# Edge blocks of 30 chunks, with the counts of a chunk copied to its first node's place among 128 columns

## What was changed

A block has 30 chunks (`KA`), so there are 108 blocks in place of 129. A block's matrix has 128 columns (`D = P`), one for each node from the block's first, and is cleared once at the start. VectorE works out each chunk's place, its first node less the block's first (`places`). ScalarE loads these places into registers and copies one chunk at a time, 5 columns to the chunk's place, each copy after the one before (semaphore `cc`): the last column a chunk writes can be overwritten by its successor, whose first matmul pair already adds what the earlier chunk counted for that node. VectorE builds the columns in five groups of six. In a convolution the product's rows are then nodes already; `sel` and the three placing products give way to one reduction over the three parts, a product with a 0/1 factor per row (`slot`) and one transpose. Four more operations in `ytab` extend the flag to the places. The diff, cut to its core:

```diff
-KA = 25
+KA = 30
 NA = -(-E // (P * KA))
 LA = -(-E // P) - (NA - 1) * KA
 MA = 5 * KA + 1
 W = 5
-D = KA * W
+D = P
 HD = NT // 2 * D
-GN = 4
-GC = KA // GN
-GM = KA - (GN - 1) * GC
-TR = -(-KA // 3)
-RS = GM * ((W + 1) * NT + P)
+GC = 6
+GN = KA // GC
+TR = KA // 3
+TH = TR // 2
...
+                           lambda: nc.gpsimd.tensor_tensor(lo_.rearrange("p (b k) -> p b k", k=KA),
+                                                           df[:, 0:NCA].rearrange("p (b k) -> p b k", k=KA),
+                                                           bc_f(first_of, NA, KA), ALU.subtract),
+                           lambda: nc.gpsimd.tensor_scalar(lo_, lo_, P - W + 0.5, None, ALU.is_gt),
+                           lambda: nc.gpsimd.tensor_tensor(da, da, lo_, ALU.add),
                            lambda: nc.gpsimd.tensor_scalar(da, da, 0.5, None, ALU.is_gt))
                 for g, (t0, n) in enumerate(GRP):
...
+                link(nc.vector.tensor_tensor(width, basef[:, 1:NA + 1], basef[:, 0:NA], ALU.subtract))
+                nc.vector.tensor_scalar(slot[:, :], width, pcol[:, :], None, ALU.is_gt)
                 evac(e, 0, "cv", nc.vector.tensor_copy, range(8, NT - 8))
-                e.wait_ge(sm["fl"], 13)
+                e.wait_ge(sm["fl"], 17)
                 nc.vector.tensor_reduce(cnt, da, AX.X, ALU.add).then_inc(sm["fc"], 1)
...
+            o0, o1 = KA * 65, KA * 65 + KA * P
             oh = big[:, o0:o1].rearrange("p (k n) -> p k n", n=P)
             aj = [Z[:, 0:HD].bitcast(BF16), big[:, o1:o1 + HD].bitcast(BF16)]
-            aw = [a.rearrange("p (c k d) -> p c k d", c=NT, k=KA) for a in aj]
+            aw = [a.rearrange("p (c d) -> p c d", d=D) for a in aj]
             iof = PS[1][:, 0:W * NT]
-            trip = [PT_[:, 1024 + 1536 * q:2560 + 1536 * q].rearrange("p (s x) -> p s x", s=3)[:, :, 0:W * NT].rearrange(
-                "p s (d c) -> p c s d", c=NT) for q in range(2)]
...
+                def places(j):
+                    nc.vector.tensor_tensor(pl[j], mt[j][0:1, 3 * KA:4 * KA], mt[j][0:1, 3 * KA:3 * KA + 1].to_broadcast([1, KA]),
+                                            ALU.subtract).then_inc(sm["pl"], 1)
...
-                    n, c0, c1, c2 = reg(e, b + 1), reg(e, 3 * b), reg(e, 3 * b + 1), reg(e, 3 * b + 2)
+                    n, seen = reg(e, b + 1), [reg(e, TH * b + g) for g in range(GN)]
                     kn = LA if last else KA
-                    if not first:
-                        e.wait_ge(sm["cm0"], c0)
+
+                    def columns(g):
+                        if GC * g < kn:
+                            if g or not first:
+                                e.wait_ge(sm["cm0"], seen[g])
+                            group(j, g, n)
+
                     e.wait_ge(sm["vw"], n)
-                    group(j, 0, n)
+                    columns(0)
                     if not first:
                         e.wait_ge(sm["mul"], b)
                     if not last:
                         prep(b + 1, 1 - j, 16 * (i + 1 + j), reg(e, b + 2))
-                    e.wait_ge(sm["cm0"], c1)
-                    group(j, 1, n)
+                    columns(1)
                     e.wait_ge(sm["pe"], n)
                     nc.vector.tensor_tensor(oh[:, 0:kn, :], bc_t(iof[:, 0:P], kn, P), bc_f(rl[j][:, 0:kn], kn, P), ALU.is_equal)
-                    e.wait_ge(sm["cm2"], c1)
-                    group(j, 2, n)
+                    columns(2)
                     if not first:
                         add(b - 1, 1 - j)
                     if not last:
                         weight(1 - j)
-                    e.wait_ge(sm["cm1"], c2)
-                    group(j, 3, n)
+                        if not first:
+                            e.wait_ge(sm["cc"], reg(e, KA * b))
+                        places(1 - j)
+                    columns(3)
+                    columns(4)
+                    if first:
+                        nc.vector.memset(big[:, o1:o1 + HD], 0.0).then_inc(sm["zj"], 1)
...
+                        if k % 3 == 0 and (t >= 2 or not first):
+                            e.wait_ge(sm["cc"], free[t])
...
-                    done = [reg(e, 3 * b + h) for h in (1, 2, 3)]
+                    kn, first, second, b = LA if at(b, NA - 1) else KA, at(b, 0), at(b, 1), reg(e, b)
+                    ready, copied = [reg(e, TH * b + h + 1) for h in range(TH)], KA * b
+                    if second:
+                        e.wait_ge(sm["zj"], 1)
                     e.wait_ge(sm[f"o{j}"], 16 * i + 16)
-                    for t in range(TL if at(b, NA - 1) else TR):
-                        e.wait_ge(sm[f"cm{t % 3}"], done[t // 3])
-                        m = min(3, KA - 3 * t)
-                        nc.scalar.activation(aw[j][:, :, 3 * t:3 * t + m, :], trip[(j + t) % 2][:, :, 0:m, :],
-                                             ACT.Copy).then_inc(sm[f"av{t % 3}"], 1)
-                short_blocks(e, turn, NA)
+                    e.sem_inc(sm["ro"], 1)
+                    e.wait_ge(sm["pl"], reg(e, b + 1))
+                    e.sem_inc(sm["rp"], 1)
+                    for k in range(kn):
+                        t = k // 3
+                        if k % GC == 0:
+                            v = nc.values_load_multi_w_load_instructions(
+                                pl[j][0:1, k:k + GC], engines=[mybir.EngineType.Activation], min_val=0, max_val=P - W,
+                                skip_runtime_bounds_check_because="the flag sends blocks with other places to the general path")[1]
+                        if k % 3 == 0:
+                            e.wait_ge(sm[f"cm{t % 2}"], ready[t // 2])
+                        if k or not first:
+                            e.wait_ge(sm["cc"], copied + k)
+                        nc.scalar.activation(aw[j][:, :, bass.ds(v[k % GC], W)], bank[3 * (t % 2) + k % 3], ACT.Copy).then_inc(sm["cc"], 1)
...
-                        dst = acc[0:64, bass.ds(at, D)]
+                        dst = acc[0:64, bass.ds(at, P)]
...
-                        t, p = tt[j][0:D, :], tp[j][0:D, :]
                         e.wait_ge(sm["tr"], b + 1)
-                        nc.vector.tensor_scalar(sel[j][0:D, :], io[0:D, 0:D], slot[0:D, bass.ds(b, 1)], None,
-                                                ALU.is_equal).then_inc(sm["ce"], 1)
                         e.wait_ge(sm["fr"], 2 * b + 6)
-                        nc.vector.tensor_copy(t, pa[j][0:D, 0:64]).then_inc(sm["ce"], 1)
-                        for q in (1, 2):
-                            e.wait_ge(sm["ce"], 8 * b + (17 + q))
-                            nc.vector.tensor_tensor(t, t, pa[j][0:D, 64 * q:64 * q + 64], ALU.add).then_inc(sm["ce"], 1)
-                        for q in (0, 1):
-                            e.wait_ge(sm["ce"], 8 * b + (20 + 2 * q))
-                            nc.vector.tensor_copy(p[:, 64 * q:64 * q + 64], t).then_inc(sm["ce"], 1)
-                            e.wait_ge(sm["ce"], 8 * b + (21 + 2 * q))
-                            nc.vector.tensor_tensor(p[:, 128:192] if q else t, t, p[:, 64 * q:64 * q + 64],
-                                                    ALU.subtract).then_inc(sm["ce"], 1)
-
-                    blocks(e, turn, NA)
-                    add(NA - 1, 0)
+                        nc.vector.tensor_reduce(tt[j], pa[j].rearrange("p (s f) -> p f s", s=3), AX.X,
+                                                ALU.add).then_inc(sm["cr"], 1)
+                        e.wait_ge(sm["cr"], b + 1)
+                        nc.vector.tensor_scalar(tt[j], tt[j], slot[:, bass.ds(b, 1)], None, ALU.mult).then_inc(sm["ce"], 1)
...
-                        e.wait_ge(sm["ce"], 8 * b + 24)
+                        e.wait_ge(sm["ce"], b + 3)
                         e.wait_ge(sm["ct"], b + 1)
-                        for q in range(3):
-                            last = nc.tensor.matmul(pt[j], tp[j][0:D, 64 * q:64 * q + 64], sel[j][0:D, :],
-                                                    start=(q == 0), stop=(q == 2))
-                        last.then_inc(sm["tr"], 1)
+                        e.sem_inc(sm["rt"], 1)
+                        nc.tensor.transpose(pt[j], tt[j], idt[:, :]).then_inc(sm["tr"], 1)
...
-                                last = nc.tensor.matmul(pa[j], buf[2 * j + h][:, D * c:D * c + P], wz[:, t, :],
+                                last = nc.tensor.matmul(pa[j], buf[2 * j + h][:, D * c:D * c + D], wz[:, t, :],
```

More of the change, by code:

```diff
@@ L37 @@
 W = 5
-D = KA * W
+D = P
 HD = NT // 2 * D
-GN = 4
-GC = KA // GN
-GM = KA - (GN - 1) * GC
-TR = -(-KA // 3)
-RS = GM * ((W + 1) * NT + P)
+GC = 6
+GN = KA // GC
+TR = KA // 3
+TH = TR // 2
+RS = GC * ((W + 1) * NT + P)
 PC_N = 7
@@ L65, in build @@
         Ad = dram("Ad", (NP + P, P))
-        Aj = [dram(f"Aj{j}", (NA // 2 + 1, P, 2 * HD), BF16) for j in range(2)]
+        Aj = [dram(f"Aj{j}", (NA // 2, P, 2 * HD), BF16) for j in range(2)]
         idt = sb("idt", [P, P])
@@ L130, in edge_phase, with pairs @@
```

(121 more changed lines are left out.)

27 lines of the change are left out of this document (10 added, 17 removed).

## The program it belongs to

```python
# layer 0: a weight matrix per edge type
W = jnp.einsum('rb,bio->rio', comp, basis)
msg = node_feats[src] * norm
s = jax.ops.segment_sum(msg, etype * N + dst, num_segments=R * N).reshape(R, N, -1)
h = relu(jnp.einsum('rni,rio->no', s, W) + bias)
...
# layer 1: two graph convolutions, norm = dinv[src] * dinv[dst]
h1 = relu(segment_sum((x @ W1)[src] * norm[:, None], dst, n) + b1)
h2 = segment_sum((h1 @ W2)[src] * norm[:, None], dst, n) + b2
...
# layers 2 and 3: an edge MLP, and a sum of own features by degree
```

## Where the time went without the edit

| what | value |
|---|---|
| median of 3 runs | 11288.53 us (11286.93 to 11288.99) |
| profiled execution: its time, its span | 11290.1 us, 11288.2 us |
| granted TensorE clock, mean over the span | 0.767 |
| busy: PE, DVE, ACT, POOL | 6827.3, 6784.8, 2830.4, 6387.9 us |
| HBM read, written | 1385.92 MB, 632.61 MB |
| typed pass, about 565 to 4650 us | gathers 3223, 3045.1 us busy |
| convolutions, about 4750 to 5840 and 5920 to 7020 us | 258 block products |
| loads of `Aj` in the convolutions (page, DMA issues) | 516 of 1531.2 KB |
| stores of `Aj` in the typed pass | 129 of 3062.5 KB |

### Its profile

One profiled execution on the slowest core, in us unless ns is written; L12 is line 12 of the kernel. 1 busy time (PEld: TensorE's weight loads), 2 busy tenths in 40 slices (PEclk: granted clock), 3 DMA queues, 4 the chain that ended last, 5 costly groups with the idle time before them and its releaser, 6 DMA issues. The chain is left out here.

```text
span 11288.2 us, 144952 instructions
## 1 busy us (share of the span) xinstructions
PE 6827.3 (60%) x52956; PEld 5229.6 (46%) x52956; DVE 6784.8 (60%) x8156; ACT 2830.4 (25%) x2654; POOL 6387.9 (57%) x6717
## 2 busy tenths in 40 slices
PE   9955555555555555599999999434334343343435
PEld 4433333333333333499989998423333333333324
DVE  5488888888888888522232223556565565655655
ACT  4433334333333343400000000222121221212212
POOL 4377777777777777200000000577777777777775
PEclk9966776776776767799999999766666666666667
DMA  9933333333333333499979997544444444444442
GB/s 384 402 117 128 128 128 128 128 128 131 130 129 131 130 130 129 148 370 370 370 276 369 370 371 301 132 107 113 107 111 110 108 113 107 112 109 108 113 107 72
DMA packets 480426, 2020.11 MB, mean 179 GB/s; under 512 B 193465, under 2 KB 246136, under 8 KB 354776
## 3 DMA queue, kind: packets, MB, share of 16 engines
q1 hardware_dynamic: 205304, 1283.59, 32.6%
q0 software_dynamic: 206272, 317.25, 11.8%
q10 hardware_dynamic: 68768, 418.23, 10.0%
HBM read 1385.92 MB, written 632.61 MB: 179 GB/s over the span
## 5 line engine op out<-in xcount | busy, mean ns | idle before, releaser
L1305 POOL DMA_INDIRECT big<-Pd,mt x3223 | 3044.8, 945 | 1072.9 <-issue 966.3
L433 POOL DMA_INDIRECT big<-Yd,ix x3223 | 3045.1, 945 | 1012.4 <-issue 981.7
L532 PE MATMUL ps<-ring 128*128 128x490 bf16 x3223 | 1414.5, 534 | 1768.8 <-DVE ring L470 1749.5
L467 DVE TENSOR_TENSOR ring<-ps,vw 128x2940 bf16<-128x2940 f32 (+1 forms) x516 | 1725.0, 3343 | 400.0 <-PE ps L534 400.0
L532 PEld LDWEIGHTS ps<-ring 128*128 128x128 bf16 x3223 | 411.9, 128 | 2563.1 <-DVE ring L470 1366.0
L1334 DVE TENSOR_TENSOR ps<-ps,big 128x1024 f32<-128x1024 f32 x403 | 481.8, 1226 | 1604.0 <-DMA big<-Pd,mt 1604.0
L1441 PE MATMUL ps<-idt,total 128*128 128x128 f32 x135 | 64.0, 474 | 2136.2 <-DVE total L1347 2136.2
L554 ACT ACTIVATE Z<-ps 128x1470 bf16<-128x1470 f32 (+1 forms) x584 | 797.8, 1400 | 1246.4 <-PE ps L534 1246.4
L554 ACT ACTIVATE big<-ps 128x1470 bf16<-128x1470 f32 (+1 forms) x576 | 785.9, 1399 | 1218.1 <-PE ps L534 1218.1
L671 PE MATMUL ps<-big,cb 128*128 128x192 bf16 x12642 | 1065.5, 246 | 0.0
L671 PEld LDWEIGHTS ps<-big,cb 128*128 128x128 bf16 x12642 | 1036.4, 98 | 11.5
(11 more groups left out here) (215 smaller groups left out, 11812.7 us busy)
## 6 DMA issues: line engine op xcount, KB each, us to landing
Yd<-big SPq DMA_DIRECT2D x196, 1024.0 KB, 8.8
Aj<-Z SPq DMA_DIRECT2D x65, 3062.5 KB, 9.9
big<-Aj SPq DMA_DIRECT2D x130, 1531.2 KB, 8.3
cb<-Aj ACTq DMA_DIRECT2D x130, 1531.2 KB, 8.4
Aj<-big SPq DMA_DIRECT2D x64, 3062.5 KB, 9.9
cb<-Aj SPq DMA_DIRECT2D x128, 1531.2 KB, 8.3
Z<-Aj ACTq DMA_DIRECT2D x128, 1531.2 KB, 8.5
dr<-in_dstr SPq DMA_DIRECT2D x135, 1152.0 KB, 7.3
```

The lines of the kernel that those rows point to most:

```text
L433: e.indirect_dma_start(gv[j][:, k, 0:64], None, table, bass.IndirectOffsetOnAxis(ap=ix[j][:, k:k + 1], axis=0)).then_inc(sm[f"g{j}"], 16)
L467: nc.vector.tensor_tensor(one[r][:, 0:m, :], bc_t(iof, m, W * NT), bc_f(vw[j][:, k], m, W * NT), ALU.is_equal)
L532: nc.tensor.matmul(PS[q][:, 0:W * NT], olo[r][:, c, :], one[r][:, c, :], start=True, stop=False)
L1305: e.indirect_dma_start(gv[j][:, k, :], None, Pd, bass.IndirectOffsetOnAxis(ap=mt[j][:, k:k + 1], axis=0)).then_inc(sm[f"g{j}"], 16)
```

## Measured

Change in run time: -3.7%.

The kernel after took 10873.24 us (median of 8 runs, 10870.76 to 10874.79) against 11288.29 us before (8 runs): a ratio of 0.9632, 95% interval 0.9622 to 0.9643, or 415 us less. The prediction of 10995 us had the direction, but not the size: it expected 293 us less, and its range began at 10925 us.

A forecast was written before the change was run, and what follows sets the result against it. The prediction took GpSimd's gathers to bound the typed pass and the loads to bound both convolutions. Its terms, 11288 - 312 (convolutions) + 15 (typed pass) + 5 (prologue), were rounded to 10995 us, range 10925 to 11095.

The forecast's parts named there:

- the two convolutions are bound by their loads: Both convolutions: loads at 370 GB/s, DMA 97% busy, set the time; each reads 346.8 MB instead of 404.5 MB.
- at the same rate: Both convolutions: with loads still at 370 GB/s, each takes 937 us instead of 1093, 312 us less in both.
- only as modelled: Convolutions: TensorE's full load beside DMA was taken as a modelled figure; at most 8.3 us per block, under the load's 8.68.
- the 20 us set aside for the other stages: Outside the convolutions: 15 us lost in the typed pass and 5 us in the prologue.
- The three placing products give way to one transpose, off the path: Convolutions: replacing the placing products by one transpose was taken to be off the path, with no saving of its own.
- The typed pass: Gathers keep the pace at 37.5 us per 30-chunk block, or VectorE (37 us) just misses it: 0 to 60 us lost, 15 taken.
- ScalarE's copies: Typed pass: 30 single copies per block take 22 us, or 27 us with register loads and semaphore, within 37.5 us.
- The way by which the kernel might have ended slower: Typed pass: copies cost ScalarE 1.5 us instead of 0.9, adding 806 us, about 11780 us; slower by over 0.2%: chance 0.07.
- The prologue: Before the typed pass: memset and flag work add a few us, taken as 5 us.

## Review

### Why the prediction was wrong in size

**Main cause of the measured 415 us.** Both convolutions are paced by TensorE's stream of products, 98 of 82.6 ns per block and what places the rows. The change makes 108 block products of 8.20 us from 129 of 8.47 us in each: 2 x (1093 - 886) = 414 us. Two parts: 21 fewer blocks in each are 356 us (with 20 of 129 blocks left out of each convolution, the kernel before took 339.0 us less), and 0.27 us less in each of the remaining 216 are 58 us. That 414 and 415 agree so closely is partly luck. By the traces the stretch of the convolutions got 424 us shorter, 10 us more than that sum. Most of these 10 us are waits at the start of a convolution, where TensorE's products waited 36.5 us in all for loads before and 28.1 us after. The typed pass and what stands ahead of it lost 8 us again.

**The step that failed: "the two convolutions are bound by their loads", and so "at the same rate" 312 us.** I took 97% DMA busy and 370 GB/s for the loads' limit, and priced both convolutions by their bytes, a block of the new kernel at 3.211 MB at 370 GB/s = 8.68 us. It took 8.20 us, at 392 GB/s, while a block before took the 8.47 us that its bytes gave at 370. The direction was right all the same, since by bytes as by products 21 blocks fewer are less time. With the loads cut to a seventh the kernel after took 10869.95 us, a ratio of 0.9636 where the change has 0.9632; with a quarter of the products, the loads alone reached 425 GB/s in the kernel before, 7.40 us a block (10986.56 us in one run). The DMA share did not tell the two apart: it was 0.97 at 370 GB/s, 0.99 at 392 and 1.01 at 426. The HBM Reference of the Trainium skill (section "Specifications (TRN2)") says that a core streaming alone measures about 425 GB/s; the runs with a quarter of the products agree, with 425 and 426.

The evidence was at hand: between 5000 and 5800 us TensorE waited for no load, only 14.9 us for its own issue, and one matmul per 83.9 ns (9538 in 800 us) times the 101 of a block gave the same 8.47 us. I called TensorE full "only as modelled" and used its rate as an upper bound for the new block (8.3 us); as the price it would have given 2 x (129 x 8.47 - 108 x 8.3) = 392 us, and with the 20 us set aside for the other stages a time of 10916 us, 43 us above the measured one. The section "Back-to-back issue gap" of the Trainium skill's page TensorE: Matmul & The Clock Gate gives N / 2.4 + 2.5 ns as the spacing of an isolated matmul of N columns at the full clock, and says that a stream of weight loads and matmuls keeps other spacings. Worked out from that formula, an estimate for 192 columns is 82.5 ns. The trace has 82.6 ns in a stream of weight load and product, with the granted clock at 1.00, that is at 2.4 GHz: here the formula holds for a stream too.

**"The three placing products give way to one transpose, off the path" failed with it.** The placing was given no price of its own. It stood on TensorE's path: with one placing product left of the three the kernel before took 11253.48 us, 26.4 us less; from three products to one transpose a block got 0.27 us shorter, 58 us in all.

**The typed pass: right in its time, at the edge in its cause.** I expected the gathers to keep the pace, with VectorE at 37 of 37.5 us, busy 31 us and waiting near 6, and 0 to 60 us lost. It measured 30.9 us busy (0.823 of 37.5), 6.6 us of waits (176.4 us in 26.7 blocks) and 37.56 us from one block to the next, and the convolutions began 8.4 us later. But the pace has passed to the chain of VectorE and TensorE: with two thirds of the gathers left out a block took 37.55 us and the kernel 10869.35 us, no change.

**ScalarE's copies: right.** 22 to 27 us per block were forecast; six copies take 4.92 us in the timeline, 24.6 us per block. The profile puts 1.28 ms of the waits of TensorE's weight loads between 600 and 4500 us down to a copy, where the kernel before had 0.08 ms. The trace between 2000 and 3000 us says that these copies hold nothing up: the counts' first matmul after a wait of over 1 us starts 0.12 to 0.14 us after the end of VectorE's last operation on the columns, all 106 times, whether the wait is put down to VectorE (96) or to a copy (10). No run took the copies away. The way by which the kernel might have ended slower, 1.5 us per copy, did not come: 0.82 us.

**The prologue: nothing.** 5 us were set aside for the flag and a memset; the first gather starts at 565.1 us, before at 566.2 us. The memset, 5.3 us on VectorE, stands in the first block of the typed pass and is within the 8.4 us.

### What to carry to other kernels

A rate in GB/s and a DMA share near 1 say how much was moved, and not what bounds it: ask who waits for whom, and if the consumer never waits for a load, price the stage by the consumer's instructions. When two candidates give the same time per block for the kernel before, price the kernel after with both and let the range hold both. And where one stage has several engines within a few per cent of each other, a larger block can hand the pace from one to another at no gain, as here in the typed pass.

### What the runs showed that was not expected

- A DMA share of 0.97 at 370 GB/s with the loads in fact held back by their consumer: the same loads ran at 425 GB/s once TensorE made only a quarter of its products.
- Rows of 12250 and of 12544 bytes load equally fast (425 and 426 GB/s).
- Three small bf16 products among the large ones cost TensorE 0.38 us per block and one costs 0.28, so the first costs far more than each further one (0.05); an f32 transpose of a 128 x 64 tile costs 0.11. Why the first product costs more than the transpose stays open.
- ScalarE's copies of 490 elements, one after the other to places held in registers, take 0.82 us per chunk from start to start; three chunks in one copy at fixed places took 1.48 us, 0.49 us per chunk.
